# Band attention in a transformer layer: q's block-diagonal form read by DMA, the band mask carried by extra rows of the score operands, and heads gathered on VectorE

## What was changed

Four things are replaced. `qx` is read block by block from a copy of q in DRAM into a buffer that GpSimd has filled with zeros once, with three buffers in place of two and four blocks innermost, so that consecutive columns of a block lie 8 bytes apart. Rows 96 to 127 of `qx` and of the keys hold a one-hot query (times 60000) and the band (0 or -60000), so that the score matmul adds the mask itself; the keys are kept in two copies, for even and for odd blocks. The output is normalised by four VectorE operations, one for each head's 32 partitions, that write only that head's columns. A transpose of 32x32 squares on VectorE then takes the place of the split into o_hi and o_lo and of the merging matmuls. The columns of the projection weights and the order of q's tokens are permuted to suit.

```diff
-BIG = -1.0e30
+BIG = -60000.0
...
+    query, column = np.arange(QB)[:, None], np.arange(SP)[None, :]
+    first, place = column // QB, column % QB
+    mask = np.zeros((QB, 2, SP), np.float16)
+    for parity in range(2):
+        begins = (first % 2 == parity) & (first < S // QB)
+        ends = (first % 2 != parity) & (first > 0)
+        key = column - HALF
+        seen = (key >= 0) & (key < S) & ((begins & (place >= query)) | (ends & (place <= query)))
+        mask[:, parity] = np.where(seen, 0.0, BIG)
+    c["c_mask"] = mask.reshape(QB, -1).view(np.uint16)
+    chosen = np.tile(np.eye(QB, dtype=np.float16)[:, None, :, None] * np.float16(-BIG), (1, HG, 1, BLK))
+    c["c_chosen"] = chosen.reshape(QB, -1).view(np.uint16)
...
+        k3 = sb("k3", [P, 2, 2, NG, SP], FP16, actx)
+        qx = sb("qx", [P, QBUF, NG, UB // BLK, HG * QB, BLK], FP16, actx)
...
+        oc = sb("oc", [P, 2, UB, NG, HD], F32, actx)
+        at = sb("at", [P, UT], F32, actx)
+        rden = sb("rden", [P, 2, 2, NG], F32, actx)
...
+        def qx_block(u, g, blk):
+            return qx[:, u % QBUF, g, blk // BLK, :, blk % BLK]
+        def keys(b, g, blk):
+            return k3[:, b % 2, blk % 2, g, QB * blk:QB * blk + KW]
+        def qx_read(queue, u, h):
+            b, half = divmod(u, 2)
+            for term in range(NTERM):
+                first = 32 * term + HD * h
+                src = q_parts[b, term, half, 32 * h:32 * h + 32, :].rearrange("(r g) t -> r (g t)", g=NG)
+                to = qx[first:first + HD, u % QBUF].rearrange("p g w c b -> p (g w) (c b)")
+                queue.dma_start(to[:, :, h * QB * BLK:(h + 1) * QB * BLK],
+                                src.rearrange("r (w t) -> r w t", t=QB * BLK)).then_inc(qx_in[u % QBUF], 16)
+        def k_read(queue, b, parity):
+            for term in range(NTERM):
+                to = k3[32 * term:32 * term + 32, b % 2, parity, :, HALF:HALF + S]
+                src = k_parts[b, term].rearrange("(r g) t -> r g t", g=NG)
+                queue.dma_start(to, src).then_inc(k3_in, 16)
...
+            def q_write(b):
+                sp.wait_ge(qk_hi_done, 2 * b + 1)
+                for u in range(2):
+                    sp.dma_start(q_parts[b, 0:3:2, u].rearrange("n p t -> p n t"),
+                                 qk_hi[:, 0, u * UT:(u + 1) * UT].unsqueeze(1).to_broadcast([P, 2, UT])).then_inc(parts_out[0][0], 16)
+                sp.wait_ge(spare_free, count("q", b))
+                sp.dma_start(q_parts[b, 1].rearrange("u p t -> p u t"),
+                             qk_lo[:, 0, :].rearrange("p (u t) -> p u t", u=2)).then_inc(parts_out[0][1], 16)
...
+            def q_reads(u):
+                sp.wait_ge(parts_out[0][0], 32 * (u // 2 + 1))
+                sp.wait_ge(parts_out[0][1], 16 * (u // 2 + 1))
+                if u >= QBUF:
+                    sp.wait_ge(t_filled, 4 * (u - QBUF + 1))
+                for h in range(HG):
+                    qx_read(sp, u, h)
...
+                    q_write(b)
+                    k_write(b)
+                    k_reads(b)
+                    q_reads(2 * b)
...
+                if n % 7 == 4 and n // 7 + 1 < B:
+                    q_reads(2 * (n // 7 + 1) + 1)
...
+            for i in range(QBUF):
+                gp.memset(qx[0:KR, i].rearrange("p g w c b -> p (g w c b)").bitcast(F32), 0.0).then_inc(zeroed, 1)
...
-            def o_low(n):
-                j = n % 4
-                gp.wait_ge(o_hi_done, n + 1)
-                gp.tensor_tensor(o_lo[:, j].rearrange("p s (g c) -> p s g c", g=NG),
-                                 o32[:, n % 2, :].rearrange("p (g s c) -> p s g c", g=NG, s=2),
-                                 o_hi[:, j].rearrange("p s (g c) -> p s g c", g=NG),
-                                 ALU.subtract).then_inc(o_lo_done, 1)
...
-            def o_high(n):
-                act.wait_ge(o32_done, n + 1)
-                if n % 4 == 0 and n >= 4:
-                    act.wait_ge(spare_filled, count("AT", n // 4 - 1))
-                act.activation(o_hi[:, n % 4].rearrange("p s (g c) -> p s g c", g=NG),
-                               o32[:, n % 2, :].rearrange("p (g s c) -> p s g c", g=NG, s=2), ACT.Copy).then_inc(o_hi_done, 1)
...
+            def merged_high(u):
+                act.wait_ge(at_done, u + 1)
+                if u >= 1:
+                    act.wait_ge(spare_filled, count("WO", u - 1))
+                act.activation(at_hi[:], at[:], ACT.Identity, bias=bias[:, 2:3]).then_inc(at_hi_done, 1)
...
+            for h in range(HG):
+                lanes = slice(HG * HD * h, HG * HD * (h + 1))
+                src = w_proj[lanes, 4 * D + E:4 * D + E + 2].rearrange("(g r) c -> r g c", g=NG)
+                act.dma_start(qk_bias[lanes, :], src).then_inc(qk_bias_in, 16)
+            for i in range(2):
+                for parity in range(2):
+                    act.dma_start(k3[KR:P, i, parity], c_mask[:, parity * SP:(parity + 1) * SP].bitcast(FP16)
+                                  .unsqueeze(1).to_broadcast([QB, NG, SP])).then_inc(const_in, 16)
+            for i in range(QBUF):
+                act.dma_start(qx[KR:P, i].rearrange("p g w c b -> p (g w) (c b)"), c_chosen.bitcast(FP16)
+                              .unsqueeze(1).to_broadcast([QB, NG * UB // BLK, HG * QB * BLK])).then_inc(const_in, 16)
...
+            act.wait_ge(parts_out[0][0], 32)
+            act.wait_ge(parts_out[0][1], 16)
+            act.wait_ge(zeroed, ZERO)
+            qx_read(act, 0, 3)
+            act.wait_ge(parts_out[1][0], 16)
+            act.wait_ge(parts_out[1][1], 16)
+            k_read(act, 0, 0)
...
             def reciprocals(n):
                 ve.wait_ge(o_filled, n + 1)
-                o = o_bank[n % 2][:, 0:NG * OC].rearrange("p (g c) -> p g c", g=NG)
                 steps[0] += 1
-                ve.reciprocal(rden[:], o[:, :, 64:66]).then_inc(chain, 1)
-            def mask_heads(n):
+                ve.reciprocal(rden[:, n % 2], weighted(n)[:, :, 64:66].rearrange("p g s -> p s g")).then_inc(chain, 1)
+            def normalise(n):
                 ve.wait_ge(chain, steps[0])
-                steps[0] += 1
-                ve.tensor_tensor(rmask[:], rden[:].unsqueeze(3).to_broadcast([P, NG, 2, HG]),
-                                 small[:, SM_HEAD:SM_HEAD + HG].unsqueeze(1).unsqueeze(1).to_broadcast([P, NG, 2, HG]),
-                                 ALU.mult).then_inc(chain, 1)
-            def normalise(n):
-                ve.wait_ge(chain, steps[0])
-                o = o_bank[n % 2][:, 0:NG * OC].rearrange("p (g c) -> p g c", g=NG)
-                if n >= 2:
-                    ve.wait_ge(o_lo_done, n - 1)
-                ve.tensor_tensor(o32[:, n % 2, :].rearrange("p (g a c) -> p g a c", g=NG, a=8),
-                                 o[:, :, 0:64].rearrange("p g (a c) -> p g a c", a=8),
-                                 rmask[:].rearrange("p g s h -> p g (s h)").unsqueeze(3).to_broadcast([P, NG, 8, HD]),
-                                 ALU.mult).then_inc(o32_done, 1)
+                u, j = divmod(n, SPU)
+                first, second = PAIRS[j]
+                for h in range(HG):
+                    lanes = slice(QB * h, QB * h + QB)
+                    num = weighted(n)[lanes, :, 0:64].rearrange("p g (s c) -> p s g c", s=2)[:, :, :, HD * h:HD * h + HD]
+                    ins = ve.tensor_tensor(oc[lanes, u % 2, first:second + 1:second - first], num,
+                                           rden[lanes, n % 2].unsqueeze(3).to_broadcast([QB, 2, NG, HD]), ALU.mult)
+                ins.then_inc(oc_done, 1)
+            def merge_heads(u):
+                ve.wait_ge(oc_done, SPU * (u + 1))
+                if u >= 1:
+                    ve.wait_ge(at_hi_done, u)
+                ve.transpose(at[:], oc[:, u % 2].rearrange("p b g c -> p (b g c)")).then_inc(at_done, 1)
+            def merged_low(u):
+                ve.wait_ge(at_hi_done, u + 1)
+                if u >= 1:
+                    ve.wait_ge(spare_filled, count("WO", u - 1))
+                ve.scalar_tensor_tensor(out=at_lo[:], in0=at[:], scalar=bias[:, 2:3], in1=at_hi[:],
+                                        op0=ALU.add, op1=ALU.subtract).then_inc(at_lo_done, 1)
...
-                    mask_heads(s - LAG_O)
-                if s < SPU * (NU - 1) and j >= 2:
-                    expand(u + 1, j - 2)
-                if 0 <= s - LAG_O < SPU * NU:
                     normalise(s - LAG_O)
+                    if (s - LAG_O) % SPU == SPU - 1:
+                        merge_heads((s - LAG_O) // SPU)
...
+                    pe.wait_ge(qx_in[u % QBUF], 16 * NTERM * HG * (u // QBUF + 1))
+                    pe.wait_ge(k3_in, 16 * NTERM * 2 * (u // 2 + 1))
                 bank, b, blk = s_bank[n % 2], u // 2, (u % 2) * UB + 2 * j
-                pe.matmul(bank[:, :].rearrange("p (s g k) -> p s g k", s=2, g=NG), onehot,
-                          mask[:, blk:blk + 2, :].unsqueeze(2).to_broadcast([QB, 2, NG, KW]),
```

(125 more changed lines are left out.)

91 lines of the change are left out of this document (34 added, 57 removed).

## What the kernel has to compute

```python
q = (x @ Wq + bq).reshape(B, S, nh, hd)          # nh 16, hd 8; k and v likewise
scores = jnp.einsum('bqhd,bkhd->bhqk', q, k) / jnp.sqrt(hd)
idx = jnp.arange(S)
band = jnp.abs(idx[:, None] - idx[None, :]) <= 16
scores = jnp.where(band[None, None, :, :], scores, -jnp.inf)
attn = jax.nn.softmax(scores, axis=-1)
out = jnp.einsum('bhqk,bkhd->bqhd', attn, v).reshape(B, S, Hs)
y = out @ Wo + bo                                # then layernorm(x + y), experts, layernorm
```

## The kernel as it stood

| | |
|---|---|
| median of 3 runs | 290.64 us (290.51 to 291.98) |
| profiled execution | span 289.0 us, mean granted clock 0.708 |
| TensorE / weight loads | 177.8 us (62%) / 141.0 us (49%) |
| VectorE | 200.4 us (69%) |
| ScalarE | 137.4 us (48%) |
| GpSimd | 173.9 us (60%) |

### Its profile

The page is one execution under the profiler, slowest core; times in us unless marked ns, Lnnn a source line. Parts: engine busy times, 40 slices in busy tenths (PEclk is TensorE's granted clock), DMA queues, the critical chain, the costliest instruction groups (busy, mean ns, idle before and its releaser), DMA issues.

```text
span 289.0 us, 5352 instructions
## 1 busy us (share of the span) xinstructions
PE 177.8 (62%) x1808; PEld 141.0 (49%) x1808; DVE 200.4 (69%) x574; ACT 137.4 (48%) x290; POOL 173.9 (60%) x235
## 2 busy tenths in 40 slices
PE   1358969698896978689474042002499999991000
PEld 0034746475664856458364042002389999981000
DVE  1237497979999799997975564852957677781282
ACT  3136479658465754747442110940145666650034
POOL 7153377475596945969468776889901444347282
PEclk9999568859577565857555555555759999997555
DMA  6487789584013840000001000104000222001744
GB/s 181 153 202 210 229 246 335 172 228 137 2 57 113 241 140 2 10 11 31 9 21 37 20 29 28 37 28 98 5 0 3 71 54 57 27 23 41 200 111 130
DMA packets 31242, 26.96 MB, mean 93 GB/s; under 512 B 2544, under 2 KB 27888, under 8 KB 31088
## 3 DMA queue, kind: packets, MB, share of 16 engines
q1 hardware_dynamic: 27312, 22.13, 26.5%
q0 software_dynamic: 1792, 3.44, 3.7%
q10 hardware_dynamic: 2112, 1.05, 1.2%
HBM read 16.89 MB, written 11.06 MB: 97 GB/s over the span
## 4 chain that ended last, share of the span: by engine, by line
DVE 32%; issue 23%; POOL 20%; PE 14%; DMA 6%; ACT 3%; SPq 1%; POOLq 0%; ACTq 0%; DVEq 0%
POOL returned L548 8%; POOL dispatched L498 5%; DVE nmax L823 4%; DVE ret L889 3%; DVE vx_lo L726 3%; DVE nmax L828 2%; DVE o L756 2%; PE s_bank L964 2%; PE s_bank L958 2%; PE t_bank L984 2%; POOL rstd L521 2%; DMA y<-returned 2%; DMA half<-c_half 2%; PE t_bank L979 1%; DVE qk_lo L719 1%
## 5 line engine op out<-in xcount | busy, mean ns | idle before, releaser
L548 POOL DMA_INDIRECT returned<-ye,ret x24 | 22.6, 941 | 34.9 <-DVE ye L898 29.7
L616 ACT ACTIVATE p<-t_bank 128x512 f32<-128x512 f32 x32 | 19.0, 593 | 27.6 <-PE t_bank L984 27.4
L310 POOL TENSOR_TENSOR p_lo<-p,p_hi 128x512 f16<-128x512 f32 x21 | 24.3, 1161 | 12.3 <-ACT p_hi L617 11.7
L446 POOL TENSOR_TENSOR o_lo<-o,o_hi 128x256 f16<-128x256 f32 x32 | 23.1, 721 | 13.9 <-ACT o_hi L567 13.8
L663 ACT ACTIVATE gate<-s_bank 128x320 f32<-128x320 f32 x32 | 14.0, 437 | 24.0 <-PE t_bank L1126 24.0
L823 DVE TENSOR_REDUCE nmax<-s_bank 128x8 f32<-128x512 f32 x32 | 21.6, 678 | 4.9 <-PE s_bank L964 4.9
L567 ACT ACTIVATE o_hi<-o 128x256 f16<-128x256 f32 x32 | 13.3, 416 | 24.6 <-DVE o L756 20.2
L908 DVE TENSOR_TENSOR h<-gate,t_bank 128x320 f32<-128x320 f32 x32 | 15.4, 483 | 13.4 <-ACT gate L663 13.4
L463 POOL TENSOR_SCALAR qx<-q,f32c 96x512 f16<-96x512 f16 x24 | 16.6, 699 | 10.2 <-DMA q<-qk_parts 10.0
L1001 PE MATMUL o_bank<-vx_hi,p_hi 128*128 128x66 f16 x128 | 21.4, 232 | 1.7 <-DVE p_lo L310 1.5
L958 PE MATMUL s_bank<-half 32*128 32x512 bf16 x32 | 15.7, 490 | 10.0 <-POOL qx L463 8.8
(11 more groups left out here) (159 smaller groups left out, 672.0 us busy)
## 6 DMA issues: line engine op xcount, KB each, us to landing
w_raw<-W SPq DMA_DIRECT2D x24, 256.0 KB, 5.5
qk_parts<-qk_hi SPq DMA_DIRECT2D x8, 256.0 KB, 2.1
returned<-zero SPq DMA_DIRECT2D x1, 2048.0 KB, 13.2
y<-returned SPq DMA_DIRECT2D x8, 256.0 KB, 4.6
q<-qk_parts SPq DMA_DIRECT2D x12, 128.0 KB, 2.7
k<-qk_parts SPq DMA_DIRECT2D x12, 128.0 KB
dispatched<-c_disp SPq DMA_DIRECT2D x1, 1300.0 KB, 7.0
xe<-dispatched SPq DMA_DIRECT2D x8, 130.0 KB, 2.3
```

The source lines that it names most:

```text
L310: engine.tensor_tensor(p_lo[:, n % 2, :], p32[:, n % 2, :], p_hi[:, n % 2, :], ALU.subtract).then_inc(p_lo_done[n % 2], 1)
L446: gp.tensor_tensor(o_lo[:, j].rearrange("p s (g c) -> p s g c", g=NG), o32[:, n % 2, :].rearrange("p (g s c) -> p s g c", g=NG, s=2), o_hi ...
L548: gp.indirect_dma_start(back, bass.IndirectOffsetOnAxis(ap=ret[0:n, e % 4, j:j + 1], axis=0), ye[0:n, e % 2, j, :], None).then_inc(returne ...
```

## Timing with the edit

The edit cost 6.2% of the run time.

The changed kernel takes 309.0 us (median of 4 runs, 307.96 to 311.58) against 291.31 us before (median of 4): ratio 1.0618, 95% interval 1.0567 to 1.0669. The profiled execution spans 306.1 us against 289.0 us. It is 6% slower although every engine is busy for less time.

The account below looks back on a forecast made before the run. The prediction took VectorE to bound the attention loop. From 291.31 us, about 15 us less in the loop and 2 us less in the drain, against 3 us more at the start, gave 277 us, range 266 to 288.

Parts of the forecast that it names:

- VectorE's own work hardly changes: Attention loop: about 26.5 us of rmask and o plus 7 us of expansion become 32 plus 3 us.
- With less work on GpSimd, VectorE's operations are no longer stretched: Attention loop: with half of GpSimd's loop work gone, the cast of nmax, averaging 0.97 us, takes 0.19 us when undisturbed.
- 15 us a unit instead of 17, so 15 us less over eight units: Attention loop: a unit of four steps was to take 15 us instead of 17, saving about 15 us over eight units.
- The start loses 3 us: Before the first scores: score-operand constants, filling q with zeros and more DMA issues were to cost some 3 us.
- The drain gains 2 us: After the attention loop: a shorter drain was to save some 2 us.
- The strongest way to slower: Attention loop: normalising operations at 0.35 us each and small block DMAs bringing q late at unit starts, 296 us; slower 0.13.

## Looking back

### Why the prediction was wrong

The forecast was 277 us, from 291, and the kernel took 309.0 us. The main cause is the row of DMA issues on SyncE: twelve reads of q a unit at 0.65 us each, 8.3 us in all with the gaps between them, in one queue in order with the keys' reads and the weight loads. Between 30 and 150 us TensorE idled 33.2 us ahead of the score products that open each step, 20.5 us of it put down to these reads and 12.7 us to nothing that the profile names. With three reads of the same pieces a unit (the heads then not kept apart) the kernel took 283.5 us and that idle time was 7.7 us; with twelve reads of an eighth of the data, each issued in less than half the time, 287.9 us and 12.8 us; with the twelve reads issued from ScalarE's queue for all units but the first, 295.4 us and 24.2 us; with q expanded by the engines again, 292.6 us.

- **VectorE's own work hardly changes.** Right. It was put at 0.25 us for each normalising operation and 0.4 us for the transpose; they took 0.22 and 0.45 us, and VectorE's busy time went from 200.4 to 196.6 us. One cost was missing: the low part of the merged output (`at_lo`), whose input is now written by the transpose, took 0.83 us in place of 0.47 us between 30 and 150 us.
- **With less work on GpSimd, VectorE's operations are no longer stretched.** Right for the two short operations on `nmax`, the negated score maxima. Their cast to bfloat16, 0.97 us before, took 0.205 us; with the expansion of q back on GpSimd it took 0.55 us. The Trainium skill says under "SBUF — State Buffer", section "Who interferes with whom", that a cast can enter a mode in which it and GpSimd exclude each other for a whole instruction. The trace agrees with it in these lengths; the mode itself it does not show. The subtraction behind the cast went from 0.55 to 0.19 us, so the two gave back some 1.1 us a unit. The long operations had not been stretched: the reduction over the scores took 0.68 us before and after. GpSimd was said to lose half of its work; o_lo and the expansion were 31.7 of its 80.4 us between 30 and 150 us.
- **15 us a unit instead of 17, so 15 us less over eight units.** This is the step that failed. It counted what the engines do, took q to be there, and put the wait for SyncE's issues in the loop at nothing. From unit 0 to unit 7 the loop took 15.0 us more (124.4 in place of 109.4 us), since the reads of units 2, 3 and 4 came late: those three took 67.3 us in place of 48.1 us. Once the reads ran ahead, two units took 30.9 us (121.4 to 152.3), 15.5 a unit. So the pace was nearly right, but what it saves was too large: before, the loop took 15.6 us a unit on average over the same units, and only the stretch that was looked at took 17. With three reads a unit the loop ran at 14.7 us a unit and gained 6.5 us, not 15.
- **The start loses 3 us.** Too small: it lost 8.7 us. The issues of q account for some 3 us (with three reads a unit, 5.7 us are left). Projecting q from permuted columns is a part, 2.7 us where the keys, projected next from columns in order, took 1.5 us, both at a granted clock of 1.00. Behind ScalarE's eleven issues the first weights are converted at 8.9 instead of 5.8 us; but with seven of them moved back, q was projected 3.4 us earlier and the first scores began only 0.2 us earlier. What sets the rest of the start was not settled.
- **The drain gains 2 us.** It gained 5.4 us: from unit 7's score maxima to the expert weights 38.8 instead of 44.2 us, and 38.8 us too in the kernel whose engines expand q. In the kernel before, o_lo (4.6%), the product of reciprocals and head mask (3.8%) and o_hi (1.9%) stood in the chain of waits of that stretch; no run takes them out one by one.
- **The strongest way to slower.** It named reads of q that come late at unit starts, and gave 296 us, with normalising operations of 0.35 us as the other half. The mechanism was the right one, but it got no price of its own, and the other half did not happen (0.22 us). The row was there: the kernel before issued its reads of q at 0.43 us each, so twelve a unit meant some 5 us of SyncE where there had been 0.65 us.

The Trainium skill says in "DMA: Bandwidth & Descriptors", section "Rules for kernel authors", that many small transfers should be made into one large one, and that spreading them over the engines that issue them only saves issue time. The runs agree on both: 16 KB reads joined into 64 KB ones (with another output) took 25.5 us off, the same reads on another queue 13.6 us.

What stays open beside the start: 292.6 us with the engines' expansion means that the other three parts together were worth nothing here: 5.4 us won in the drain against as much lost in the start and 2.5 us lost in the loop. Why units still started late with the reads on ScalarE's queue stays open too.

### What to carry to other kernels

Moving work from engines to DMA moves it also to the queue that issues it. Count a stage's DMAs, take the time of one issue from the queue's timeline, and lay the row in program order beside what else stands in that queue, before the saved engine time is booked. Where engines wait on tiles that a queue feeds, ask when the last of a group is issued, not how many bytes it has.

### What the runs showed of the hardware

- The time of an issue depends on the DMA's shape (medians): 652 ns for 8 partitions of 8 pieces of 256 bytes, 608 ns for 32 partitions of 8 pieces, 295 ns for 8 partitions of one piece. Four times the data for less time an issue was not expected, nor that a smaller shape halves it.
- One issue can hold a queue for long. The first weight load right behind the 2 MB fill of `returned` took 9.6 us to issue (9.1 us in the kernel before), where the median of the 24 loads was 0.44 us.
- A projection whose consecutive moving columns lie 64 bytes apart, in groups of four, let its successor start 0.84 to 0.86 us later, for 512 columns. With columns in a row it was 0.39 to 0.43 us early in the kernel, and 0.21 to 0.22 us from 69.6 us on, both at a recorded granted clock of 1.00; the spaced columns took as long there as early. Rows of TensorE's timeline in the changed kernel, of q, then of the keys, early and late:

```profile
10.62 1.02 PE L1035 MATMUL m_bank<-xT_hi,wp_hi 128*128 128x512 f16 x1 [4.97 <-ACT xT_hi L582]
11.46 1.03 PE L1036 MATMUL m_bank<-xT_hi,wp_lo 128*128 128x512 f16 x1
...
13.18 0.60 PE L1035 MATMUL m_bank<-xT_hi,wp_hi 128*128 128x512 f16 x1
13.57 0.63 PE L1036 MATMUL m_bank<-xT_hi,wp_lo 128*128 128x512 f16 x1
...
65.00 1.02 PE L1035 MATMUL m_bank<-xT_hi,wp_hi 128*128 128x512 f16 x1
65.84 1.03 PE L1036 MATMUL m_bank<-xT_hi,wp_lo 128*128 128x512 f16 x1
...
69.56 0.38 PE L1035 MATMUL m_bank<-xT_hi,wp_hi 128*128 128x512 f16 x1
69.77 0.38 PE L1036 MATMUL m_bank<-xT_hi,wp_lo 128*128 128x512 f16 x1
```

- The score products that stream q with 8 bytes between columns took longer too, but only at the high clock. Eight of them took 0.42 us before and 0.64 us or more after at a granted clock of 1.00, and 0.65 and 0.66 us at 0.50. Their means over both clocks, 279 ns before and 297 ns after between 30 and 140 us, hide this. They also went from 96 to 128 rows; no run changes the spacing alone. First the kernel before, then the changed one, both at 1.00:

```profile
48.27 0.42 PE L984 MATMUL t_bank<-qx,k 96*64 96x128 f16 x8
```

```profile
68.36 0.64 PE L998 MATMUL t_bank<-qx,k 128*64 128x128 f16 x8
```
